# A hybrid attention kernel: x loaded in two parts, its first eight tiles' moments and powers taken ahead of the others

## The chip, the cores and the metric

The kernel runs on one core of a Trainium2 chip. The metric is the device time of one execution in microseconds. All engines of the core (TensorE, VectorE, ScalarE, GpSimd, SyncE) run their own instruction streams and wait for one another by semaphores.

## The reference

Three layers run one after the other over 16 sequences of 256 tokens with 256 channels; each normalises its input rows, and its result is added to the stream x.

```python
x   = layernorm(x);  qkv = x @ w_qkv.T + b_qkv          # 16 heads of 16
q,k = rope(q), rope(k);  att = softmax(causal(q k^T / 4)) v
x  += att @ w_out.T + b_out
# routed feed-forward: layernorm twice, signs, best cluster and route, a spline on 4 channels
x  += scatter(spline(x_slice))
# gated delta rule, 16 heads of 128: convolutions, silu, a state per sequence, a gate, Wo
x  += delta(layernorm(x)) @ Wo
# then the feed-forward once more
```

The change lies in the preparation of the first layer: for each row of x the mean and the variance, the variance plus 1e-5 raised to the power -1/2, and with both the normalised row `xn`.

## The kernel before

`stream` holds all of x in SBUF, 32 tiles of 128 rows (`TILES`), two to a sequence. Stage A (attention) goes sequence by sequence: `start()` prepares sequence 0 up to its rotation, then `body(0)`, a loop over the bodies 1 to 14, and `body(15)`. In a body each engine has its order written out by hand, and the next sequence is prepared in between. Later stages (feed-forward, the delta rule in 64 steps, feed-forward again) follow; the change doesn't touch them.

**SyncE (lines 378 to 403).** It issues, in this order: the biases; x in four quarters of eight tiles, all on the semaphore `loaded_x`; `w_qkv`, `w_out` and the tables of cosines and sines on `loaded_a`; then it waits for the split bias from GpSimd (`split_bias`), stores it in DRAM, waits for the store and loads it again as `bias_rows`, the fifth and last load on `loaded_a`. Behind that stand gamma, beta, the slopes (2 MB, broadcast) and the table of the routes.

**GpSimd (lines 644 to 684).** Its stream begins with an increment of each semaphore of three groups, then constants (identity, masks, memsets), then the split of the bias into three parts (lines 667 to 671), then the power over `rstd` (line 675), then a few more constants. From line 709 on a loop serves the feed-forward of one sequence after the other.

**VectorE (lines 1189 to 1208).** `all_moments` waits for all four quarters of x, then takes the eight tiles of each quarter in a loop of four rounds: eight `bn_stats`, eight `bn_aggr`, a copy into `moments`. One instruction adds eps for all 32 tiles (line 1201, signal `A["var"]`). Then VectorE waits for the power (`A["rstd"]`) and for `loaded_a`, and `normalised(0)` writes `xn` (line 1215). `start()` is the rotation of the two tiles of sequence 0 (`rope`, lines 1226 to 1233). In `body(0)` come twelve row minima of the scores (`minima`, line 1338), among them `normalised(1)`, `slope_signs` (line 1312, which waits for the slopes), the division by the row sums and the rotation for sequence 1.

**TensorE (lines 1736 to 1820)** waits for `loaded_a` at 80, all five loads, ahead of everything. Then it turns `xn` (line 1747), projects (bias at line 1751, weights at line 1753), turns the rotated queries and keys (line 1778), scores (lines 1811 and 1816), turns the probabilities (line 1826) and applies them (line 1841). **ScalarE** copies what TensorE has turned and takes the exponentials (line 908) behind the minima.

Of the kernel before, what the change touches and what calls it, by code (L numbers as in the profile page):

```python
# [14 lines left out]
ALU = mybir.AluOpType  # L15
# [6 lines left out]
TILES = SEQS * TPS  # L22
# [8 lines left out]
EPS = 1e-5  # L31
# [16 lines left out]
def past(count):  # L48


    return count + 1
# [47 lines left out]
def first(b):  # L99
    return isinstance(b, int) and b == 0  # L100
# [57 lines left out]
def program(nc, io):  # L158
    ctx = ExitStack()
    with ctx:  # L160
# [3 lines left out]
        def sem(name):  # L164
            return ctx.enter_context(nc.semaphore(name))
# [4 lines left out]
        stream = sb("stream", [P, TILES, C])  # L170
        ident = sb("ident", [P, P])
        ones_row = sb("ones_row", [1, P])
        half_neg = sb("half_neg", [P, TILES])
        moments = sb("moments", [P, TILES, 2])
        rstd = sb("rstd", [P, TILES])
        stats = sb("stats", [P, 8, 6])
# [7 lines left out]
        mom8 = sb("mom8", [P, 8, 2])  # L184
        pad = sb("pad", [P, 1])
# [12 lines left out]
        invT_dram = nc.dram_tensor("invT_scratch", [STEPS // BATCH, P, BLK * BLK], F32).ap()  # L198

        loaded_x = sem("loaded_x")  # L200
        loaded_a = sem("loaded_a")
        loaded_bias = sem("loaded_bias")
        split_bias = sem("split_bias")
# [2 lines left out]
        v_step = sem("v_step")  # L206
# [77 lines left out]
        def sc(name, shape, dt=F32):  # L284
# [68 lines left out]
        A = {k: sem("A_" + k) for k in (  # L353
            "xn", "xTp", "xT", "qkv", "rope", "v", "rotp", "qkT", "score", "low", "exp", "pT",
            "probT", "av", "att", "attTp", "attT", "yout", "res", "var", "rstd")}
# [22 lines left out]
        def _(sp):  # L378
            n = 4 * C // P
            sp.dma_start(bias[0:3 * C // n, :], io["b_qkv"].rearrange("(p n) -> p n", n=n)).then_inc(loaded_bias, 16)  # L380
            sp.dma_start(bias[3 * C // n:, :], io["b_out"].rearrange("(p n) -> p n", n=n)).then_inc(loaded_bias, 16)
            for g in range(4):
                n = TILES // 4
                sp.dma_start(stream[:, g * n:(g + 1) * n, :],
                             io["x"][g * n * P:(g + 1) * n * P, :].rearrange("(n p) c -> p n c", p=P)
                             ).then_inc(loaded_x, 16)
            sp.dma_start(w_qkv[:], io["w_qkv"].rearrange("(k p) n -> p k n", p=P)).then_inc(loaded_a, 16)
            sp.dma_start(w_out[:], io["w_out"].rearrange("(k p) n -> p k n", p=P)).then_inc(loaded_a, 16)
            sp.dma_start(cosT[:], io["cos"].rearrange("(j p) n -> p j n", p=P)).then_inc(loaded_a, 16)
# [2 lines left out]
            sp.dma_start(bias_dram.rearrange("k (p n) -> p k n", p=P), bias_part[:]).then_inc(stored_bias, 16)  # L392
            sp.wait_ge(stored_bias, 16)
            sp.dma_start(bias_rows[:], bias_dram).then_inc(loaded_a, 16)

            row = io["slopes"].rearrange("(a r) j k -> a (r j) k", a=1)
            sp.dma_start(gam[:], io["gamma"].rearrange("(a n) -> a n", a=1).broadcast_to([P, C])).then_inc(R["loaded"], 16)
# [244 lines left out]
        def _(pool):  # L642

            for signals in (A, R, Z):
                for signal in signals.values():
                    pool.sem_inc(signal, 1)
            ch = Chain(pool, p_step)
            ch.link(pool.memset(ident[:], 0.0))
            ch.link(pool.affine_select(out=ident[:], in_=ident[:], compare_op=ALU.not_equal, fill=1.0,
                                       base=0, pattern=[[-1, P]], channel_multiplier=1))  # L650
# [21 lines left out]
            n0 = ch.n  # L672
            pool.wait_ge(A["var"], past(1))
            pool.wait_ge(consts, 3)
            pool.tensor_tensor(rstd[:], rstd[:], half_neg[:], ALU.pow).then_inc(A["rstd"], 1)

            ch.link(pool.iota(ranki[:].rearrange("p (c i) -> p c i", c=CLUSTER), [[-P, CLUSTER], [-1, ROUTES // CLUSTER]],
                              base=0, channel_multiplier=0))
# [3 lines left out]
            ch.link(pool.memset(eps4[:], EPS))  # L682
            pool.memset(tiles0["run_min"][:], 2 * FAR).then_inc(R["cons"], 1)
            pool.memset(tiles0["run_nmax"][:], 2 * FAR).then_inc(R["cons"], 1)

            def scales(T, g, w):

# [168 lines left out]
            g, b, w = drained(STEPS + LAG_N)  # L856
# [328 lines left out]
        def _(dve):  # L1185
            ch = Chain(dve, v_step)
            base = 0

            def all_moments(eps_to, ready):

                with dve.Fori(0, TILES // 8) as t:
                    c = Chain(dve, v_step, base + 3 * t)
                    for i in range(8):
                        ins = dve.bn_stats(stats[:, i, :], stream[:, bass.ds(t * 8 + i, 1), :].rearrange("p a c -> p (a c)"))
                    c.link(ins)
                    dve.memset(pad[:], 0.0)
                    for i in range(8):
                        ins = dve.bn_aggr(mom8[:, i, :], stats[:, i, :])
                    c.link(ins)
                    c.link(dve.tensor_copy(moments[:, bass.ds(t * 8, 8), :], mom8[:]))  # L1200
                dve.tensor_scalar(rstd[:], moments[:, :, 1], EPS, None, ALU.add).then_inc(ready, 1)
                return base + 3 * (TILES // 8)

            dve.wait_ge(loaded_x, 64)
            base = all_moments(rstd, A["var"])
            dve.wait_ge(A["rstd"], past(1))
            dve.wait_ge(consts, 13)
            dve.wait_ge(loaded_a, 80)
            base_a = base
            PER_A = 4  # L1210

            def normalised(b):
# [104 lines left out]
            def residual_a(b):  # L1317
                dve.wait_ge(A["yout"], past(b + 1))
                x2 = stream[:, bass.ds(2 * b, 2), :].rearrange("p j c -> p (j c)")
                dve.tensor_tensor(x2, x2, bank[1][:], ALU.add).then_inc(A["res"], 1)  # L1320

            def body(b, more):
# [12 lines left out]
                def minima(u):  # L1335
                    hs, _ = unit(u)
                    dve.wait_ge(A["score"], past(UNITS * b + u + 1))
                    dve.tensor_reduce(row_min[:, u % 4, 0:len(hs)], bank[SCORE_BANKS[u % 4]][:].rearrange("p (h s) -> p h s", h=len(hs)),  # L1338
                                      AX.X, ALU.min).then_inc(A["low"], 1)
# [8 lines left out]
                minima(0), minima(1)  # L1348
                if not first(b):
                    residual_a(b - 1)  # L1350
                minima(2), minima(3)
                examined(0)
                minima(4), minima(5)
# [13 lines left out]
                weighted_values(1)  # L1367

            normalised(0)
            ch = Chain(dve, v_step, base_a)  # L1370

            def start():
                rope(0, 0, ch), rope(0, 1, ch)

            sequences(dve, start, body)
            residual_a(SEQS - 1)
# [890 lines left out]
```

## Time and profile before

| | us |
|---|---|
| median of 3 runs | 3299.02 (3291.29 to 3299.6) |
| the profiled execution | 3290.8 |
| its span, first to last instruction | 3288.9 |
| TensorE busy | 2928.9 (89%) |
| VectorE busy | 2503.2 (76%) |
| ScalarE busy | 2093.2 (64%) |
| GpSimd busy | 1808.7 (55%) |

The profile is of one execution. Its rows give the start of a piece of work in microseconds from the first instruction, its length, the engine (PE is TensorE, DVE VectorE, ACT ScalarE, POOL GpSimd, SPq the queue of SyncE), the line of the kernel, the operation, what it writes and reads, and in brackets how long the engine stood idle ahead of it and what ended that. A busy share over the whole span says little on the first 60 us, in which the engines wait for one another; those are read from the rows in order of time.

### The profile page before, as it was taken

To read this page: it belongs to the slowest core of one execution; us is meant where nothing else is said; L and a number is where in the kernel's file an instruction comes from. 1 tells how busy PE (TensorE), PEld (TensorE's weight loads), DVE (VectorE), ACT (ScalarE), POOL (GpSimd) and SP (SyncE) were. 2 spreads that over 40 slices of the span, in tenths; PEclk is the share of its full clock that TensorE was granted. 3 is DMA by queue.
4 is the path that set the end of the run, shared out by engine and by line. 5 is a ranking of instruction groups with operands and counts; after the bars stand their busy time and mean duration, and the time that the engine had idled before them with its cause. 6 is when DMAs were issued, how large, how long until landed. Compare 5 with 4: busy or idle time off the path is not lost.

```text
span 3288.9 us, 60848 instructions
## 1 busy us (share of the span) xinstructions
PE 2928.9 (89%) x19888; PEld 2424.0 (74%) x19888; DVE 2503.2 (76%) x6373; ACT 2093.2 (64%) x4556; POOL 1808.7 (55%) x1913
## 2 busy tenths in 40 slices
PE   4999999945669999999999999999999999987863
PEld 3777777734558888888888888888888888865652
DVE  4556665574668788788888888888888888889986
ACT  2555655523447777777777777777777777754531
POOL 1111111132677667676676767768676686766442
PEclk9999999957889999999999999999999999989985
DMA  2000000002575656746656566566666566543311
GB/s 94 1 0 0 0 0 0 1 26 74 162 201 165 194 181 176 208 142 200 199 165 197 159 195 194 163 195 177 181 188 184 174 176 196 162 131 91 102 34 51
DMA packets 572119, 422.72 MB, mean 129 GB/s; under 512 B 228691, under 2 KB 475219, under 8 KB 571734
## 3 DMA queue, kind: packets, MB, share of 16 engines
q1 hardware_dynamic: 571862, 419.51, 44.0%
q8 instruction: 135, 2.21, 0.3%
q14 instruction: 122, 1.00, 0.1%
HBM read 276.39 MB, written 143.01 MB: 128 GB/s over the span
## 4 chain that ended last, share of the span: by engine, by line
PE 73%; DVE 12%; POOL 7%; ACT 3%; issue 3%; DMA 1%; SPq 0%; DVEq 0%; POOLq 0%; ACTq 0%
PE bank L1987 25%; PE bank L2038 15%; PE bank L2135 6%; PE bank L1841 5%; POOL oT L805 4%; PE bank L2043 3%; PE bank L1753 3%; PE bank L1816 3%; PE bank L1826 3%; PE bank L2018 2%; PE bank L2026 1%; ACT oT L1092 1%; DVE acc L1534 1%; PE bank L1795 1%; PE bank L1811 1%
## 5 line engine op out<-in xcount | busy, mean ns | idle before, releaser
L772 POOL TENSOR_TENSOR acc<-acc,shifted 128x510 f32<-128x510 f32 x384 | 585.6, 1527 | 553.7 <-DVE acc L1534 550.5
L1534 DVE SCALAR_TENSOR_TENSOR acc<-bank,conv_w,acc 128x254 f32<-128x254 f32 (+1 forms) x1536 | 628.6, 471 | 98.5 <-ACT acc L1022 95.1
L1987 PE MATMUL bank<-x_k,w_kq 128*128 128x256 f32 x2048 | 503.6, 391 | 13.0 <-DMA x_k<-xT_scratch 8.9
L1020 ACT ACTIVATE shifted<-bank,conv_w 128x255 f32<-128x255 f32 x768 | 367.0, 478 | 217.9 <-issue 147.3
L1022 ACT ACTIVATE acc<-bank,conv_b,conv_w 128x256 f32<-128x256 f32 x768 | 439.9, 573 | 0.0
L1987 PEld LDWEIGHTS bank<-x_k,w_kq 128*128 128x128 f32 x2048 | 378.4, 194 | 80.8 <-issue 31.8
L789 POOL TENSOR_TENSOR inv<-inv,outer 128x30 f32<-128x30 f32 (+14 forms) x480 | 258.4, 538 | 37.6
L2135 PE MATMUL bank<-w_o,oT 128*128 128x256 f32 x1024 | 246.3, 385 | 33.5 <-POOL oT L805 33.5
L786 POOL TENSOR_TENSOR outer<-inv 128x30 f32<-128x30 f32 (+14 forms) x480 | 236.2, 492 | 30.6 <-DMA inv<-L_scratch 2.8
L1987 PE MATMUL bank<-x_g,w_g 128*128 128x256 f32 x1024 | 251.1, 389 | 0.0
L2018 PE MATMUL bank<-kq 128*128 128x256 f32 x1024 | 244.4, 382 | 5.1 <-ACT kq L1032 4.0
L2135 PEld LDWEIGHTS bank<-w_o,oT 128*128 128x128 f32 x1024 | 190.6, 191 | 77.8 <-issue 52.1
L689 POOL TENSOR_TENSOR frs<-fvar,half_neg 128x2 f32<-128x2 f32 (+1 forms) x27 | 26.2, 970 | 393.5 <-DVE fvar L1254 393.5
L805 POOL TENSOR_TENSOR oT<-oT,gT 128x512 f32<-128x512 f32 x128 | 205.6, 1625 | 63.2 <-ACT oT L1092 63.2
L1987 PE MATMUL bank<-x_v,w_v 128*128 128x256 f32 x1024 | 234.7, 381 | 3.4 <-DVE acc L1534 3.0
L1841 PEld LDWEIGHTS bank<-vx,probT 128*128 128x128 f32 x1536 | 189.1, 192 | 37.4 <-issue 31.0
L908 ACT ACTIVATE prob<-bank,row_min 128x256 f32<-128x256 f32 (+1 forms) x512 | 179.7, 446 | 55.3 <-DVE row_min L1338 55.3
L1046 ACT COPY vn<-bank 128x512 f32<-128x512 f32 x128 | 74.2, 586 | 219.1 <-PE bank L2026 219.0
L1557 DVE TENSOR_TENSOR LM<-bank,dec 128x512 f32<-128x512 f32 x256 | 164.3, 680 | 62.1 <-PE bank L2018 61.9
L1987 PEld LDWEIGHTS bank<-x_v,w_v 128*128 128x128 f32 x1024 | 189.2, 190 | 29.7 <-issue 7.0
L2018 PEld LDWEIGHTS bank<-kq 128*128 128x128 f32 x1024 | 187.2, 192 | 27.0 <-ACT kq L1032 5.7
L1987 PEld LDWEIGHTS bank<-x_g,w_g 128*128 128x128 f32 x1024 | 189.4, 195 | 23.8 <-issue 2.4
(235 smaller groups left out, 6539.9 us busy)
## 6 DMA issues: line engine op xcount, KB each, us to landing
abc<-decay_scratch SPq DMA_DIRECT2D x64, 512.0 KB, 6.0
q_scratch<-kq SPq DMA_DIRECT2D x64, 512.0 KB, 6.9
L_scratch<-LM SPq DMA_DIRECT2D x64, 512.0 KB, 3.5
M_scratch<-LM SPq DMA_DIRECT2D x64, 512.0 KB, 6.7
LTm<-L_scratch SPq DMA_DIRECT2D x64, 512.0 KB, 4.5
MTm<-M_scratch SPq DMA_DIRECT2D x128, 256.0 KB, 4.3
kqm<-q_scratch SPq DMA_DIRECT2D x64, 512.0 KB, 4.1
k_scratch<-knw SPq DMA_DIRECT2D x64, 258.0 KB, 4.8
```

Source lines behind the costliest of these rows:

```text
L772: pool.tensor_tensor(dst, dst, shifted[:, u % 2, :, 1:], ALU.add).then_inc(Z["sumk" if u < 4 else "sumv"], 1)
L786: pool.tensor_tensor(prod, block3[:, 0:t, t:t + 1].broadcast_to([P, t, w]), block3[:, t:t + 1, t + 1:].broadcast_to([P, t, w]), ALU.mult). ...
L789: pool.tensor_tensor(block3[:, 0:t, t + 1:], block3[:, 0:t, t + 1:], prod, ALU.add).then_inc(Z["cut"], 1)
L805: pool.tensor_tensor(oT[:, c], oT[:, c], gT[ph % 2][:, :, c * P:(c + 1) * P], ALU.mult).then_inc(Z["oG"], 1)
L1020: act.activation(shifted[:, u % 2, i % 2, 1:], pj[:, 0:SEQ - 1], ACT.Copy, scale=conv_w[:, kind, bass.ds(head, 1), TAPS - 2:TAPS - 1].rear ...
L1022: act.activation(acc[:, kind, i], pj, ACT.Identity, scale=conv_w[:, kind, bass.ds(head, 1), TAPS - 1:TAPS].rearrange("p a b -> p (a b)"), ...
L1534: dve.scalar_tensor_tensor(out=acc[:, kind, i, t:], in0=pj[:, 0:SEQ - t], scalar=wcol, in1=acc[:, kind, i, t:], op0=ALU.mult, op1=ALU.add) ...
L1841: mm = pe.matmul(bank[(3, 1)[j]][:, h * (HD + 1):(h + 1) * (HD + 1)], probT[:, u % 4, (m * (j + 1) + st) * P:(m * (j + 1) + st + 1) * P], ...
L1987: mm = pe.matmul(dst[:, i * SEQ:(i + 1) * SEQ], w[:, k, head * DK:(head + 1) * DK], x[:, k, :], start=(k == 0), stop=(k == CT - 1))
L2018: mm = pe.matmul(dst[:, (i % 2) * 2 * P:(i % 2 + 1) * 2 * P], kq[:, i, c, 0, :], kq[:, i, c].rearrange("p a t -> p (a t)"), start=True, st ...
L2038: mm = pe.matmul(dst[:, i * P:(i + 1) * P], lhsT[:, i], rhs[:, i], start=True, stop=True)
L2135: mm = pe.matmul(bank[7][:, c * C:(c + 1) * C], oT[:, c, i], w_o[:, i], start=(i == 0), stop=(i == HG - 1))
```

## The change

x is loaded in two parts. The first quarter stays where it was; the other three move behind `bias_rows` on SyncE's queue and signal a semaphore of their own, `loaded_rest`. VectorE's loop over the four quarters becomes straight code: the moments of the first eight tiles and their eps, `normalised(0)`, the moments of the second eight after `loaded_rest`, the first rotation, the moments of the third and fourth eight, and one eps for the last 24 tiles. GpSimd's power over 32 columns becomes one over 8 columns in the old place and one over 24 behind its last constants. In `body(0)` VectorE waits for the second power ahead of its third minima.

```diff
+        loaded_rest = sem("loaded_rest")
...
-            for g in range(4):
+            def load_x(g, signal):
                 n = TILES // 4
                 sp.dma_start(stream[:, g * n:(g + 1) * n, :],
                              io["x"][g * n * P:(g + 1) * n * P, :].rearrange("(n p) c -> p n c", p=P)
-                             ).then_inc(loaded_x, 16)
+                             ).then_inc(signal, 16)
+
+            load_x(0, loaded_x)
...
             sp.dma_start(bias_rows[:], bias_dram).then_inc(loaded_a, 16)
+            for g in range(1, 4):
+                load_x(g, loaded_rest)
...
-            pool.tensor_tensor(rstd[:], rstd[:], half_neg[:], ALU.pow).then_inc(A["rstd"], 1)
+            pool.tensor_tensor(rstd[:, 0:8], rstd[:, 0:8], half_neg[:, 0:8], ALU.pow).then_inc(A["rstd"], 1)
...
+            pool.wait_ge(A["var"], past(2))
+            pool.tensor_tensor(rstd[:, 8:], rstd[:, 8:], half_neg[:, 8:], ALU.pow).then_inc(A["rstd"], 1)
...
-            dve.wait_ge(loaded_x, 64)
-            base = all_moments(rstd, A["var"])
+            dve.wait_ge(loaded_x, 16)
+            moments_of(0, 0)
+            dve.tensor_scalar(rstd[:, 0:8], moments[:, 0:8, 1], EPS, None, ALU.add).then_inc(A["var"], 1)
             dve.wait_ge(A["rstd"], past(1))
             dve.wait_ge(consts, 13)
-            dve.wait_ge(loaded_a, 80)
...
             normalised(0)
-            ch = Chain(dve, v_step, base_a)
+            dve.wait_ge(loaded_rest, 48)
+            moments_of(1, 3)
+            dve.wait_ge(loaded_a, 80)
+            ch = Chain(dve, v_step, 6)

             def start():
                 rope(0, 0, ch), rope(0, 1, ch)
+                moments_of(2, 8)
+                moments_of(3, 11)
+                dve.tensor_scalar(rstd[:, 8:], moments[:, 8:, 1], EPS, None, ALU.add).then_inc(A["var"], 1)
...
                 minima(0), minima(1)
                 if not first(b):
                     residual_a(b - 1)
+                if first(b):
+                    dve.wait_ge(A["rstd"], past(2))
                 minima(2), minima(3)
```

`moments_of(t, count)` is one round of the old loop written out: eight `bn_stats`, eight `bn_aggr` and the copy, each handed on by `v_step`.

SyncE's queue at the start, before (`stream<-in_x x4` are the quarters of x):

```order
L384 DMA stream<-in_x 128x8x256 x4
L387 DMA w_qkv<-in_w_qkv 128x2x768
L388 DMA w_out<-in_w_out 128x2x256
L389 DMA cosT<-in_cos 128x2x8
L390 DMA sinT<-in_sin 128x2x8
L392 DMA bias_scratch<-bias_part 128x3x8 [waits split_bias]
L394 DMA bias_rows<-bias_scratch 3x1024 [waits stored_bias]
L397 DMA gam<-in_gamma 128x256
L398 DMA bet<-in_beta 128x256
L399 DMA selr<-in_slopes 128x4096
```

and in the changed kernel:

```order
L385 DMA stream<-in_x 128x8x256
L390 DMA w_qkv<-in_w_qkv 128x2x768
L391 DMA w_out<-in_w_out 128x2x256
L392 DMA cosT<-in_cos 128x2x8
L393 DMA sinT<-in_sin 128x2x8
L395 DMA bias_scratch<-bias_part 128x3x8 [waits split_bias]
L397 DMA bias_rows<-bias_scratch 3x1024 [waits stored_bias]
L385 DMA stream<-in_x 128x8x256 x3
L402 DMA gam<-in_gamma 128x256
L403 DMA bet<-in_beta 128x256
L404 DMA selr<-in_slopes 128x4096
```

Three quarters of x moved past the weights and past two waits, to the place ahead of gamma, beta and the slopes.

VectorE from the end of the moments to the first minima, before (the loop of four rounds stands ahead of these rows):

```order
L1201 TENSOR_SCALAR rstd<-moments 128x32
L1215 TENSOR_SCALAR xn<-stream,moments,rstd 128x256 [waits loaded_a,A_xTp,consts,A_rstd]
L1215 TENSOR_SCALAR xn<-stream,moments,rstd 128x256 [waits A_xTp]
L1226 TENSOR_TENSOR rope_t<-bank,cosT 128x256 [waits A_qkv]
```

and in the changed kernel, from the normalised tiles to the rotation, and from its end to the third minima:

```order
L1219 TENSOR_SCALAR xn<-stream,moments,rstd 128x256 [waits A_xTp]
L1200 BN_STATS stats<-stream 128x6 [waits loaded_rest]
L1200 BN_STATS stats<-stream 128x6 x7
L1202 MEMSET pad 128x1 [waits v_step]
L1204 BN_AGGR mom<-stats 128x2 x8
L1206 COPY moments<-mom 128x16 [waits v_step]
L1230 TENSOR_TENSOR rope_t<-bank,cosT 128x256 [waits A_qkv,loaded_a,v_step]
```

```order
L1237 TENSOR_TENSOR rot<-rope_t 128x32x8
L1200 BN_STATS stats<-stream 128x6 x8
L1202 MEMSET pad 128x1 [waits v_step]
L1204 BN_AGGR mom<-stats 128x2 x8
L1206 COPY moments<-mom 128x16 [waits v_step]
L1200 BN_STATS stats<-stream 128x6 [waits v_step]
L1200 BN_STATS stats<-stream 128x6 x7
L1202 MEMSET pad 128x1 [waits v_step]
L1204 BN_AGGR mom<-stats 128x2 x8
L1206 COPY moments<-mom 128x16 [waits v_step]
L1385 TENSOR_SCALAR rstd<-moments 128x24 [waits v_step]
L1342 TENSOR_REDUCE row_min<-bank 128x4 [waits A_score] x2
L1342 TENSOR_REDUCE row_min<-bank 128x4 [waits A_score,A_rstd]
```

One set of eight tiles stands now between the normalised tiles and the rotation, two sets between the rotation and the minima, and the third minima carry the wait for the second power.

## Rows read from the trace of the kernel before

**Rows 1.** The chain of waits: start us, us, what.
```profile
4.61 11.87 DMA stream<-in_x
```

**Rows 2.** The instructions in order of time, SyncE's queue: start us, us, what.
```profile
19.70 0.37 SPq L392 DMA_DIRECT2D bias_scratch<-bias_part  x1
22.29 0.31 SPq L394 DMA_DIRECT2D bias_rows<-bias_scratch  x1
```

**Rows 3.** Tile stream (issue times in ns), and DMA issues with us to landing.
```profile
L384 SPq DMA_DIRECT2D stream<-in_x x4: 420/1194/2758, 1.7 to 4.6; - x4
...
DMA to landing us min/median/max: 5.7/9.5/11.9
...
selr<-in_slopes SPq DMA_DIRECT2D x1, 2048.0 KB, 8.0
...
bet<-in_beta SPq DMA_DIRECT2D x1, 128.0 KB, 5.0
...
bias_scratch<-bias_part SPq DMA_DIRECT2D x1, 6.0 KB, 2.6
```

**Rows 4.** In order of time, 16 to 39 us: VectorE and GpSimd.
```profile
16.73 2.71 DVE L1194 BATCH_NORM_STATS2 stats<-stream 128x6 f32 x8 [16.73 <-DMA stream<-in_x]
...
19.48 0.19 POOL L671 CAST bias_part<-bias_rest 128x8 bf16<-128x8 f32 x1
...
20.26 0.17 DVE L1200 COPY moments<-mom 128x16 f32 x1
...
33.12 0.18 DVE L1201 TENSOR_SCALAR rstd<-moments 128x32 f32<-128x32 f32 x1 [0.22 <-DVE moments L1200]
33.38 5.44 POOL L675 TENSOR_TENSOR rstd<-rstd,half_neg 128x32 f32<-128x32 f32 x1 [13.71 <-DVE rstd L1201]
```

**Rows 5.** In order of time, 39 to 70 us: TensorE, VectorE and ScalarE.
```profile
39.75 1.08 PE L1747 MATMUL bank<-ident,xn 128*128 128x128 f32 x4 [39.75 <-DVE xn L1215]
...
47.20 0.42 DVE L1226 TENSOR_TENSOR rope_t<-bank,cosT 128x256 f32<-128x256 f32 x1 [7.60 <-PE bank L1753]
...
55.54 1.29 DVE L1338 TENSOR_REDUCE row_min<-bank 128x4 f32<-128x512 f32 x2 [3.83 <-PE bank L1816]
...
56.27 2.17 ACT L908 ACTIVATE prob<-bank,row_min 128x128 f32<-128x128 f32 x8 [0.29 <-DVE row_min L1338]
...
56.57 1.16 PE L1816 MATMUL bank<-kT,qT 64*128 64x128 f32 x16
...
57.66 0.66 PE L1826 MATMUL bank<-ident,prob 128*128 128x128 f32 x4
57.76 1.29 DVE L1338 TENSOR_REDUCE row_min<-bank 128x4 f32<-128x512 f32 x2 [0.93 <-PE bank L1816]
...
58.84 1.14 ACT L908 ACTIVATE prob<-bank,row_min 128x128 f32<-128x128 f32 x4
...
59.30 1.13 PE L1816 MATMUL bank<-kT,qT 64*128 64x256 f32 x8
...
65.71 4.41 DVE L1312 TENSOR_REDUCE pk<-selr 128x256 f32<-128x4096 f32 x1
```

**Rows 6.** Lines 689 and 734, powers on GpSimd: ns min/median/max, first and last start.
```profile
L689 POOL TENSOR_TENSOR frs<-fvar,half_neg x27: 706/708/2060, 99.3 to 3205.1; 128x2 f32<-128x2 f32 x22, 128x4 f32<-128x4 f32 x5
...
L734 POOL TENSOR_TENSOR rstd<-rstd,half_neg x8: 1007/1254/1921, 718.2 to 760.9; 128x4 f32<-128x4 f32 x8
```

**Rows 7.** Busy us (instructions) of PE, PEld, DVE, ACT, POOL, granted clock, DMA share, GB/s.
```profile
10.00:12.00 2.00, 0.00 (x0) 0.00 (x0) 0.00 (x0) 0.00 (x0) 0.00 (x0) 1.00 1.10 351
```

**Rows 8.** The same for TensorE alone, 762 to 772 us: busy us, clock, DMA share, GB/s.
```profile
762.00:763.00 1.00, 0.01 (x1) 1.00 0.70 99
...
764.00:765.00 1.00, 0.00 (x0) 0.53 0.00 0
...
767.00:768.00 1.00, 1.00 (x4) 0.50 0.36 143
...
771.00:772.00 1.00, 1.00 (x20) 1.00 0.00 0
```

More of the change, by code:

```diff
@@ L1187, in _, with moments_of @@
             base = 0
[L1189 to L1202, printed above, removed]
-            dve.wait_ge(loaded_x, 64)
-            base = all_moments(rstd, A["var"])
+            def moments_of(t, count):
+                c = Chain(dve, v_step, count)
+                for i in range(8):
+                    ins = dve.bn_stats(stats[:, i, :], stream[:, t * 8 + i, :])
+                c.link(ins)
+                dve.memset(pad[:], 0.0)
+                for i in range(8):
+                    ins = dve.bn_aggr(mom8[:, i, :], stats[:, i, :])
+                c.link(ins)
+                c.link(dve.tensor_copy(moments[:, t * 8:(t + 1) * 8, :], mom8[:]))
+            dve.wait_ge(loaded_x, 16)
+            moments_of(0, 0)
+            dve.tensor_scalar(rstd[:, 0:8], moments[:, 0:8, 1], EPS, None, ALU.add).then_inc(A["var"], 1)
             dve.wait_ge(A["rstd"], past(1))
             dve.wait_ge(consts, 13)
-            dve.wait_ge(loaded_a, 80)
-            base_a = base
+            base_a = 3 * (TILES // 8)
             PER_A = 4
```

## The prediction

> **What bounds the kernel now.** I read the chain of waits first, from the start: it opens with the load of x, which is still under way 16.5 us into the span, and from there to the first projection one engine waits for the other [rows 1, 4, 5]. So the preparation is paid in full, and what the reader is to see next is who holds it. SyncE issues the four quarters of x, then the weights, and only at 19.70 and 22.29 the round trip of the split bias [rows 2]. The quarters land in the order of their issue: the first 5.7 us after 1.7, at 7.4, the last 11.9 us after 4.61, at 16.5, so (16.5 - 7.4) / 3 = 3.0 us for one [rows 3]. VectorE then takes four sets of eight tiles from 16.73 to 33.12, 4.1 us a set; GpSimd raises 32 columns to a power in 5.44 us [rows 4]. The tiles of the first sequence are normalised behind that, TensorE starts at 39.75, the first rotation runs on VectorE from 47.20 to 51.71 (55.54 less the 3.83 of waiting), and the first row minima start at 55.54 [rows 5]. From there stage A is a dense chain of TensorE, ScalarE and VectorE; a shift at 55 us is handed on: the next long piece, the reduction of the slopes on VectorE at 65.71 [rows 5], follows the minima in program order.
>
> **Part 1, the first eight tiles.** Their quarter lands at 7.4 as now. The set takes 16.73 to 20.43 for its operations [rows 4] and some 0.2 for the last handover, 3.9 us, so VectorE is through at 11.6 with the added eps. That is worth nothing by itself: GpSimd issues its constants and the bias split in program order and ends them at 19.67 [rows 4], and the power stands behind them. A power of 2 columns took 0.71, of 4 columns 1.25 [rows 6], of 32 columns 5.44 [rows 4]; the line through 2 and 32 columns, 0.158 us a column, gives 1.7 us for 8 (bounds 1.25 and 5.44). It ends at 21.4, and TensorE could have its tiles 0.9 us behind that, as now (38.82 to 39.75), at 22.3. TensorE however waits for all five loads of stage A before its first transpose, the last of them the bias rows, issued at 22.29 [rows 2]; their landing isn't shown, so I take the 2.6 us of the store ahead of it: 24.9 (bounds nothing and the 5.0 us of the slower small table [rows 3], 22.3 to 27.3). TensorE starts 14.8 us earlier than now. With its intervals of now the first projection ends at 47.20 - 14.8 = 32.4.
>
> **Part 2, the other three quarters, moved behind the bias on SyncE's queue.** This is the dear one. They are issued from 22.6 on, where the bias rows' issue ends, instead of from 2.1. With the pace of now, 5.7 us for the first and 3.0 for each of two more, the last lands at 34.4. VectorE waits for all three ahead of its second set, and behind that wait stand the first rotation and all minima. Bounds: 3.15 MB at the 351 GB/s of the load now [rows 7] and no latency at all, 31.6; and, if the slopes and the two small tables queued behind (2.36 MB) take turns with x, 5.5 MB at this rate, 15.7 us, plus the 2.7 us of latency that the first quarter had over 3.0: 41.0. I take 34.4, because it is the same queue with the same transfers and the weights queued right behind them. The tables that move behind x are wanted at 65.71 only [rows 5]; the slopes land 8.0 us after their issue now [rows 3], and by some 42 then: hidden, and uncovered only beyond 20 us more.
>
> The Trainium skill (DMA: Bandwidth & Descriptors, section "Queues, rings and completion order") says that each DMA engine takes descriptors in ring order, but that a later one may finish its write first, so that completion isn't first in, first out. By its first half x lands at 34.4 as the rows above have it; the second half is a warning for the late end, 41.0.
>
> **Part 3, VectorE from there.** Second set 34.6 to 38.5, the projection (32.4) being ready: here 6 us of TensorE's lead are lost. Rotation 4.51 us as now, to 43.0 instead of 51.71. Then the third and fourth set and the sum with eps, 2 x 3.9 + 0.2, all on VectorE's queue ahead of the minima: to 51.1. Meanwhile TensorE and ScalarE turn and score; that took 3.83 us from the rotation's end to the minima [rows 5], so the scores are there at 46.8, or at 50.7 if all of it took twice as long: hidden either way. First minima at 51.1 instead of 55.54, 4.4 us earlier.
>
> **Part 4, the new wait.** The third minima wait for the power of 24 columns: 0.71 + 22 x 0.158 = 4.2 us (bounds 3.2 and 5.44), from 51.2 to 55.4. Behind it on VectorE are all later minima, and behind these ScalarE's exponentials. So these minima come at 55.45 instead of 57.76, and their exponentials, 0.73 behind as for the first, at 56.2 instead of 58.84 [rows 5]: 2.65 us earlier, not 4.4.
>
> **Part 5, TensorE's rate after its pause.** TensorE's second scores end 2.2 us behind its first now (55.5 to 57.73 [rows 5]), so at 49.0 then, or by about 50.5 if it runs at half rate for a part. From there it has nothing to do until 53.25: 51.1, the 0.73 us to the exponentials and the 1.39 from these to the transposes of probabilities [rows 5]. Later in this trace the granted clock stood at 1.00 (2.4 GHz) when TensorE went idle at 762.0, was at 0.53 in the slice from 764 on, at 0.50 (1.2 GHz) in the busy slice from 767, and at 1.00 again from 771 [rows 8]. If it falls here too, the 2.77 us from those transposes to the end of the next scores (57.66 to 60.43) become up to 5.5, as four transposes took 1.08 right after the long idle and take 0.66 at 57.66 [rows 5]: the scores end at 58.5 or so, 1.9 us earlier. If not, they end at 56.0, 4.4 earlier, ScalarE's third exponentials with 2.65 are behind that, and what these have of slack now lies between: some 3.4. The pause is so near to what made the clock fall there that I weigh both, and take **2.4 us**.
>
> **Sum.** Nothing later in the program is changed, so the span becomes 3288.9 - 2.4 = 3286.5, and the profiled execution's 3290.8 us become 3288.4. The three timed runs were 3291.3, 3299.0 and 3299.6: two levels some 8 us apart, the profiled run on the lower one, the median on the upper. Against the median the time is 3299.0 - 2.4 = 3296.6 us. About 0.3%, 9.9 us, is what a measurement here can tell from no change; the gain is a quarter of that.
>
> **Rivals.** (a) Slower: x's last quarter late. If the slopes take turns with it, the second set starts at 41.2, the chain behind is 6.6 us later than in my sum, and the third minima come at 62.0 instead of 57.76: the 2.4 gained become 4.2 lost, 3303.2 against the median. It decides from a landing at 36.8 on. For it: both are in flight at once. Against it: the four quarters now land in order at 3.0 us each with the weights behind them. 0.08. (b) TensorE keeps its rate: 3.4 us, 3295.6. For it: the pause may be shorter, if the transposes run fast; against it: the projection ends near 37.2 and the rotation comes at 40.8, so TensorE has paused there already. 0.2. (c) The change does nothing: GpSimd's power for 24 columns costs the 5.44 of 32, and the bias rows or x are 1 us late: 3298.8. 0.12. (d) The level of the runs: the same 2.4 us, but the median of the changed kernel falls on the lower level, 3291.3 - 2.4 = 3288.9, 10.1 us under the time before. For it: two of the four executions shown lie there. 0.25, and some two thirds of that, with a gain over 2.2, read as faster.
>
> **How the numbers follow.** The forecast, upper level and a gain of 1.5 to 3, has 0.35. The range takes in the lower level with a gain of up to 5 (the earliest landing of x): 3291.3 - 5 = 3286; and at the top rival (a), 3303.2. Faster by over 0.3% is that part of (d): 0.17. Slower by over 0.3% would need 3308.9, beyond the late end of every bound, so only (a) on a level that no run here shows: 0.03. Within: 0.80.
>
> **What would show it.** In the new profile: TensorE's first transposes near 25 us (part 1); the second set of moments waiting for x until near 34.6 (part 2; past 37 rival (a) holds); first minima near 51 and third near 55.5 with VectorE idle for GpSimd's power in between (parts 3, 4); four transposes of probabilities at 1.1 or 0.66 us and the granted clock near 53 us (part 5); the slopes' reduction near 63.3 instead of 65.71, waiting for no load. A first rotation that waits for the projection instead of for x, or stage A that ends as late as before in spite of an earlier start, would make the prediction wrong.

## The result and the profile after

| | before | after |
|---|---|---|
| median of 6 runs each, us | 3296.07 (3291.29 to 3299.6) | 3282.57 (3278.57 to 3283.7) |
| ratio, 95% interval | | 0.9961 (0.995 to 0.9972) |
| profiled execution, us | 3290.8 | 3282.32 |
| its span, us | 3288.9 | 3280.5 |
| TensorE, VectorE, GpSimd busy, us | 2928.9, 2503.2, 1808.7 | 2930.4, 2502.4, 1810.0 |

The changed kernel is faster by 0.39%, and its time lies 3.4 us below the low end of the range. No engine has noticeably less to do; what changed is who waits.

**The start.** The instructions in order of time, changed kernel, first 62 us (start us, us, engine and line, operation, and in brackets the idle time ahead and what ended it):

```profile
19.64 1.65 POOL L680 TENSOR_TENSOR rstd<-rstd,half_neg 128x8 f32<-128x8 f32 x1
21.33 0.74 DVE L1219 TENSOR_SCALAR xn<-stream,moments,rstd 128x256 f32<-128x256 f32 x2 [10.24 <-POOL rstd L680]
...
22.64 2.72 SPq L385 DMA_DIRECT2D stream<-in_x  x3
...
23.91 1.11 PE L1759 MATMUL bank<-ident,xn 128*128 128x128 f32 x4 [23.91 <-DMA bias_rows<-bias_scratch]
...
34.56 2.71 DVE L1200 BATCH_NORM_STATS2 stats<-stream 128x6 f32<-128x256 f32 x8 [12.50 <-DMA stream<-in_x]
...
38.20 0.42 DVE L1230 TENSOR_TENSOR rope_t<-bank,cosT 128x256 f32<-128x256 f32 x1
...
42.45 2.71 DVE L1200 BATCH_NORM_STATS2 stats<-stream 128x6 f32<-128x256 f32 x8
...
46.08 2.71 DVE L1200 BATCH_NORM_STATS2 stats<-stream 128x6 f32<-128x256 f32 x8
...
49.80 1.28 DVE L1342 TENSOR_REDUCE row_min<-bank 128x4 f32<-128x512 f32 x2
...
49.98 4.18 POOL L691 TENSOR_TENSOR rstd<-rstd,half_neg 128x24 f32<-128x24 f32 x1 [27.03 <-DVE rstd L1385]
...
53.96 2.08 PE L1828 MATMUL bank<-kT,qT 64*128 64x256 f32 x8
...
54.19 1.29 DVE L1342 TENSOR_REDUCE row_min<-bank 128x4 f32<-128x512 f32 x2 [3.11 <-POOL rstd L691]
...
54.92 1.14 ACT L915 ACTIVATE prob<-bank,row_min 128x128 f32<-128x128 f32 x4 [1.75 <-DVE row_min L1342]
...
61.54 4.41 DVE L1316 TENSOR_REDUCE pk<-selr 128x256 f32<-128x4096 f32 x1
```

Against [rows 5], TensorE starts at 23.91 instead of 39.75, the first minima at 49.80 instead of 55.54, the third, which wait for the second power, at 54.19 instead of 57.76, and the reduction of the slopes at 61.54 instead of 65.71. Of TensorE's lead of 15.8 us, 4.2 us arrive. VectorE waits 12.50 us for x, and of the lead only 9.0 us are left at the first rotation (38.20 instead of 47.20). The two sets ahead of the minima leave 5.7 of these, and the wait for the second power 3.6.

**A second place, which the forecast did not have.** From 61.54 to the end of the span the changed kernel is another 4.2 us shorter. The two traces run apart at the preparation of the delta rule, between two scans (`gam_row`): from the slopes to the first scan both take 682.9 us, and from the second scan to the end 2508.5 and 2508.6, but between the starts of the two scans lie 31.84 us before and 27.50 after. I call this time the stretch. There VectorE normalises tiles in groups of four (`cxn`, line 1463 before, 1475 after), GpSimd gives each group its power (line 734, 741), and behind the last power GpSimd fills two tiles with zeros (`BDT` and `BDN`, line 739, 746). Before, in order of time:

```profile
759.59 2.42 PE L1941 MATMUL bank<-cxT,w_ab 128*32 128x256 f32 x8
...
760.90 1.01 POOL L734 TENSOR_TENSOR rstd<-rstd,half_neg 128x4 f32<-128x4 f32 x1 [3.23 <-DVE rstd L1455]
761.10 5.19 DVE L1463 TENSOR_SCALAR cxn<-stream,moments,rstd 128x256 f32<-128x256 f32 x8 [0.27 <-issue]
761.86 0.96 POOL L739 MEMSET BDT<- 128x1024 f32 x1
...
762.75 0.96 POOL L739 MEMSET BDN<- 128x1024 f32 x1
...
765.05 1.97 PE L1911 MATMUL bank<-ident,cxn 128*128 128x128 f32 x8 [3.04 <-DVE cxn L1463]
...
766.95 3.62 PE L1941 MATMUL bank<-cxT,w_ab 128*32 128x256 f32 x8
```

and after:

```profile
755.41 3.62 PE L1953 MATMUL bank<-cxT,w_ab 128*32 128x256 f32 x8
...
756.56 4.88 DVE L1475 TENSOR_SCALAR cxn<-stream,moments,rstd 128x256 f32<-128x256 f32 x8
...
756.73 1.26 POOL L741 TENSOR_TENSOR rstd<-rstd,half_neg 128x4 f32<-128x4 f32 x1 [3.24 <-DVE rstd L1467]
...
757.79 1.05 POOL L746 MEMSET BDT<- 128x1024 f32 x1
...
758.79 1.09 POOL L746 MEMSET BDN<- 128x1024 f32 x1
...
758.96 1.39 PE L1923 MATMUL bank<-ident,cxn 128*128 128x128 f32 x8
...
760.28 1.91 PE L1953 MATMUL bank<-cxT,w_ab 128*32 128x256 f32 x8
```

The same eight normalisations by themselves, line 1463 before (ns min/median/max):

```profile
L1463 DVE TENSOR_SCALAR cxn<-stream,moments,rstd x8: 400/404/2211, 761.1 to 765.9; 128x256 f32<-128x256 f32 x8
```

and line 1475 after:

```profile
L1475 DVE TENSOR_SCALAR cxn<-stream,moments,rstd x8: 401/412/1172, 756.6 to 761.0; 128x256 f32<-128x256 f32 x8
```

Before, VectorE sits idle for 0.27 us ahead of the group ("issue": for nothing that the profile shows). The memsets begin 0.76 us behind its first normalisation, and one normalisation takes 2.21 us instead of 0.41. TensorE waits 3.04 us, and the eight products behind take 3.62 us, at the granted clock of 0.50 that [rows 8] show, instead of 1.91. After, VectorE has no such idle time, and the memsets begin 1.23 us behind, when the fourth normalisation is already under way. The first four take their 0.41 us; of the last four, three are slowed, to 0.97 and 1.11 us beside the memsets and 1.17 beside a copy that GpSimd makes behind them, and TensorE runs on. I call the long normalisation and TensorE's wait for it the collision.

The Trainium skill ("SBUF — State Buffer", section "Who interferes with whom") says that VectorE's `tensor_scalar` can take a port pair that it shares with GpSimd, and that whoever issues first has it for the whole instruction while the other is blocked. The rows agree in the blocking: 2.21 us are about one normalisation and both memsets, 0.41 + 0.96 + 0.96 = 2.33. In the order they differ, if the start of a record is taken for the issue: this normalisation, the third, began at 761.75, 0.11 us ahead of the first memset, and still it waited, and for two.

### The profile page after: what moved, and what is told of

It is laid out like the page before. It is cut to its first block, busy times and chain, and to the rows that moved or that the text cites. A ratio compares the mean times of both kernels' runs of the same rounds, so it can differ in the third digit from the quotient of the medians.

```text
span 3280.5 us, 60794 instructions
## 1 busy us (share of the span) xinstructions
PE 2930.4 (89%) x19888; PEld 2424.4 (74%) x19888; DVE 2502.4 (76%) x6374; ACT 2093.4 (64%) x4556; POOL 1810.0 (55%) x1914
## 3 DMA queue, kind: packets, MB, share of 16 engines
q8 instruction: 135, 2.21, 0.3%
## 4 chain that ended last, share of the span: by engine, by line
PE 73%; DVE 12%; POOL 7%; issue 3%; ACT 3%; DMA 1%; SPq 0%; POOLq 0%; DVEq 0%; ACTq 0%
PE bank L1999 25%; PE bank L2050 15%; PE bank L2147 6%; PE bank L1853 5%; POOL oT L812 4%; PE bank L2055 3%; PE bank L1828 3%; PE bank L1765 3%; PE bank L1838 3%; PE bank L2030 2%; PE bank L2038 1%; ACT oT L1099 1%; DVE acc L1546 1%; PE bank L1807 1%; PE bank L1823 1%
```

## The experiments

Theory C: what the time gained beyond the start is the collision, which the change undoes by accident. Rival S: it is spread between executions. For the start: A, it is held by GpSimd's bias split and by x; B, by TensorE's rate. Two numbers are read from each profile: the start of the slopes' reduction (65.71 before, 61.54 after), and the stretch between the two scans. The texts put on record ahead of the runs use other letters: in e1 to e4, A is that the memsets hold up the normalisation (as in C), by chance of timing, and B that they have no part in it; in e5 and e9, P is that the place of the group in VectorE's stream decides whether it comes late, and Q that the start does.

**e1, e2: both kernels once more, unchanged.**

> The kernel before, unchanged, against itself, for a second profile and the spread of its runs. Both theories: ratio 1.000 within 0.002. Theory A (4.2 us of the change's gain lie at the start and the other 4.2 of the two profiles between 757 and 772 us, where GpSimd's memsets of the block matrices meet VectorE's normalisation of the delta rule by chance of timing): the stretch from the last scan's end at 753 us to the first matmul of the delta rule at 794 is of unequal length in different executions, by 3 to 5 us. Theory B (that stretch is always as in the first profile of before, and the change itself shortens it): within 0.3 us of the first profile, 753.06 to 793.85, 40.8 us.

> The changed kernel again, for a second profile. Both theories: ratio 0.996, start of the slopes' reduction at 61.5 us within 0.3. Theory A: the stretch from the scan's end to the first matmul of the delta rule (748.88 to about 785.9 in the first profile, 37 us) can come out at 37 or at 41. Theory B: 37 again.

e1 gave a ratio of 1.0 (0.999 to 1.0011), e2 0.9971 (0.9961 to 0.9982): some 9.6 us of 3294 instead of the 12.8 that the first comparison gave. The starts came again (65.97 and 61.47), and so did 2210 ns for a normalisation of e1 and none over 1.2 us in e2, with stretches of 29.12 and 27.41. So e1 repeats the collision, but with a stretch 2.7 us shorter than the first profile's, which neither theory of its text had (0.3 us at most, or 3 to 5). Its TensorE, in order of time:

```profile
757.60 3.62 PE L1941 MATMUL bank<-cxT,w_ab 128*32 128x256 f32 x8
...
763.06 1.10 PE L1911 MATMUL bank<-ident,cxn 128*128 128x128 f32 x8 [1.84 <-DVE cxn L1463]
764.09 1.91 PE L1941 MATMUL bank<-cxT,w_ab 128*32 128x256 f32 x8
```

Here the products ahead took 3.62 us instead of 2.42, so that TensorE waited only 1.84 us for the same long normalisation, and the granted clock was 1.00 behind it: the products took 1.91 us, not 3.62.

**e3, e4: GpSimd waits for the last normalisation ahead of its memsets**, in the kernel before (e3) and in the changed one (e4).

```diff
             pool.wait_ge(R["res"], past(FSTEPS))
+            pool.wait_ge(Z["xn"], past(FSTEPS))
             for m in (BDT, BDN):
```

> The kernel before with one wait more: GpSimd starts its memsets of the block matrices only when VectorE has normalised the last four tiles for the delta rule. Theory A (the memsets hold up VectorE's normalisation there): no normalisation longer than 0.45 us in that stretch, TensorE's pause of 3.0 us ahead of 765 us gone, 4 us less than before, ratio 0.9988. Theory B (memsets have no part in it): within 0.5 us of before, ratio 1.000, long normalisations still there.

> The changed kernel with the same wait. Theory A: within 1 us of the changed kernel (its first profile had TensorE go on without a pause there), ratio 0.996, and the difference to the fenced kernel before is the start's 4.2 us alone, 0.13%. Theory B: as the changed kernel, and 8.4 us under the fenced kernel before.

e3: 0.9978 (0.9968 to 0.9988), 7.2 us, with the start as before (65.53) and a stretch of 26.61; 4 us were expected. Its eight normalisations, line 1464:

```profile
L1464 DVE TENSOR_SCALAR cxn<-stream,moments,rstd x8: 407/408/415, 760.9 to 763.2; 128x256 f32<-128x256 f32 x8
```

The 0.27 us of idle time are still there, and the long normalisation is gone: the memsets make it, not the idle time, and one wait in a part that the change does not touch is worth most of what the change is. e4 missed: 0.998 (0.997 to 0.999) where the changed kernel's 0.996 was expected, though its stretch was short, 26.24. The wait adds nothing where the collision is gone already; whether it costs a little there stays open, since the intervals of e2 and e4 overlap.

**e5: only the loop of four rounds written out**, all else as before.

```diff
-                with dve.Fori(0, TILES // 8) as t:
...
+            for t in range(4):
+                moments_of(t, 3 * t)
```

> The kernel before with the loop over the four quarters written out, loads, power and order as before (VectorE's later instructions stand 38 places further on). The loop's rounds took 4.15 us, the written-out sets of the changed kernel 3.64: the power starts 4 x 0.5 = 2.0 us earlier, the slopes' reduction at 63.7 instead of 65.7. Theory P adds the collision's end, 27.5 us between the scans, and 6 to 8 us less in all, ratio 0.9977; theory Q: 2.0 us alone, 0.9994.

The eps came at 31.06 instead of 33.12: rounds follow each other at 3.64 us (16.52, 20.16 and 23.79) instead of 4.1. The slopes started at 64.43, so 1.3 us of these 2.1 arrived. But the ratio was 0.9974 (0.9965 to 0.9982), 8.6 us. The stretch was 27.50, as in the changed kernel: writing out a loop at the start had moved all later code of VectorE by 38 instructions, and the collision was gone 700 us later.

**e9: nothing but 40 more instructions at the head of VectorE's stream**, waits on a semaphore that is long past, on the kernel before (80 waits, two to an instruction).

```diff
+            for _ in range(80):
+                dve.wait_ge(loaded_bias, 32)
```

> The kernel before with 40 more waits at the head of VectorE's stream (on the biases' load, which has landed long before x, so they cost nothing on the path); every later instruction of VectorE stands 40 places further on, as in the changed kernel, and the start is the old one. Theory P (the place of an instruction in VectorE's stream decides whether it comes 0.27 us late, and at the delta rule's seventh normalisation that lateness lets GpSimd's memsets run into it): slopes' reduction at 65.7 us as before, no idle 0.27 us ahead of that normalisation, none of 2.2 us, 27.5 us between the two scans instead of 29 to 32, 4 to 6 us less in all, ratio 0.998 to 0.9988. Theory Q (the lateness is a matter of what the start leaves behind): idle 0.27 us and 2.2 us as before, ratio 1.000.

0.9988 (0.9979 to 0.9997), 4.0 us faster with 0.8 us of start lost (66.48). No idle time ahead of the group, a stretch of 26.24, and line 1465:

```profile
L1465 DVE TENSOR_SCALAR cxn<-stream,moments,rstd x8: 401/412/1174, 761.5 to 766.0; 128x256 f32<-128x256 f32 x8
```

So with the group 40 places further on in VectorE's stream and nothing else changed, the 0.27 us are gone, and with them the collision. Why an instruction at one place is issued 0.27 us late, no run shows.

**e10, e11: the collision put back into the changed kernel**, by one (e10) or three (e11) handovers of a tiny memset ahead of the seventh group. The edit of e11:

```diff
+                if s == FSTEPS - 2:
+                    for k in range(3):
+                        dve.memset(pad[:], 0.0).then_inc(a_step, 1)
+                        dve.wait_ge(a_step, k + 1)
```

> The changed kernel with a tiny memset and its handover ahead of the delta rule's seventh normalisation, some 0.25 us of lateness put in by hand. If lateness there is what lets GpSimd's memsets run into the normalisation: a normalisation of 2 us, TensorE's pause behind it, 29 to 32 us between the scans instead of 27.5, 2 to 6 us more than the changed kernel, ratio 0.998 to 0.9995. If not: 27.8 us and 0.3 us more, ratio 0.997.

> The changed kernel, with three handovers of a tiny memset on VectorE ahead of the last group of four normalisations but one in the delta rule's preparation; one handover held VectorE up by only 0.14 us in the run before, in which the memsets of GpSimd began 0.97 us behind the first normalisation and only the fourth was slowed. Theory (the memsets slow the group if they begin while its third normalisation is about to start): VectorE is 0.36 us or more late, the memsets begin 0.75 us or less behind the first normalisation, the third takes some 2.2 us instead of 0.41, TensorE waits some 3 us ahead of its transposes, the stretch between the two scans becomes 29 to 32 us instead of 27.5, and the time is 3 to 5 us over the changed kernel's: ratio 0.998 to 0.9985 to the kernel before. Rival (what the changed kernel gained beyond its start is spread between executions): the stretch stays at 27.5 to 27.9 and the ratio at 0.997.

e10 did not do what it should: the memsets began 0.97 us behind the first normalisation, of the first four only the fourth was slowed, to 1.13 us, the stretch was 27.10, and the ratio 0.9972 (0.9962 to 0.9982). e11, in order of time:

```profile
757.04 1.01 POOL L741 TENSOR_TENSOR rstd<-rstd,half_neg 128x4 f32<-128x4 f32 x1 [3.24 <-DVE rstd L1467]
...
757.27 5.15 DVE L1479 TENSOR_SCALAR cxn<-stream,moments,rstd 128x256 f32<-128x256 f32 x8
758.00 0.96 POOL L746 MEMSET BDT<- 128x1024 f32 x1
...
761.19 1.97 PE L1927 MATMUL bank<-ident,cxn 128*128 128x128 f32 x8 [2.99 <-DVE cxn L1479]
...
763.08 3.62 PE L1957 MATMUL bank<-cxT,w_ab 128*32 128x256 f32 x8
```

The memsets begin 0.73 us behind, one normalisation takes 2.17 us, TensorE waits 2.99 us, and the stretch is 31.90. The ratio is 0.9995 (0.9985 to 1.0004): nearly all of the gain is taken back, 8 to 11 us against the changed kernel's two comparisons and so more than the 3 to 5 that were expected. That is more than the collision accounts for (some 5.3 us at most, see below the table); the start's gain is nearly gone too in this profile, 0.7 us, and by the interval the whole gain can be up to 4.9 us, so how the sum divides stays open.

**e6, e7, e12: the start.** e6 is the changed kernel with the other three quarters of x issued ahead of SyncE's wait for the split bias. e7 has besides the second set of moments ahead of VectorE's wait for the first power, and the other two behind `normalised(0)`. e12 is the changed kernel with x as it is, but GpSimd's 124 increments of the semaphores of the later stages moved from the head of its stream to behind the constants. The first piece below belongs to e6 and e7, the others to e12:

```diff
+            for g in range(1, 4):
+                load_x(g, loaded_rest)
             sp.wait_ge(split_bias, 1)
...
-            for signals in (A, R, Z):
-                for signal in signals.values():
-                    pool.sem_inc(signal, 1)
+            for signal in A.values():
+                pool.sem_inc(signal, 1)
...
+            for signals in (R, Z):
+                for signal in signals.values():
+                    pool.sem_inc(signal, 1)
             pool.wait_ge(A["var"], past(2))
```

> The changed kernel with the other three quarters of x issued ahead of the wait for the split bias, right behind the weights; nothing else differs. x lands by 18 us, so VectorE takes the second set behind the normalised tiles, from 22.1 to 25.8, and the rotation waits for the projection at 31.2 instead of x. First minima at 43.6, third at 48, slopes' reduction at 55.3 instead of 61.5: 6.2 us less than the changed kernel, ratio 0.995. Rival (x isn't what the rotation waits for in the changed kernel): within 1 us of it, 0.997.

> As the one with x early, and all four sets of moments taken while TensorE waits or projects: the second ahead of the normalised tiles, the third and fourth behind them, ahead of the rotation, so that the second power runs beside the rotation. Rotation from 31.3 to 36.3, first minima 3.8 us behind at 40.1, no wait for the power at the third; slopes' reduction at 50.3: 11 us less than the changed kernel, 5 less than with x early alone, ratio 0.9937. Rival (the sets ahead of the minima cost nothing, TensorE's scores are the later ones): as with x early alone.

> The changed kernel, with GpSimd's increments of the later stages' semaphores (groups R and Z) moved from the head of its stream to behind the constants, ahead of the wait for the last 24 tiles. Theory (the start is held by GpSimd: its increments hold the bias split, this the store, and this the three quarters of x): store issued at 9.7 instead of 19.71, x from 12.7, second set of moments at 24.6 instead of 34.56, first minima at 39.8 instead of 49.80, third minima at 44.2 instead of 54.19, slopes at 51.5, or at 55 if TensorE's granted clock stays at 0.50 for 9 us as in one run before; the time some 10 us under the changed kernel's, ratio 0.993 to 0.995 to the kernel before. Rival (x is held by the transfers ahead of it, not by its issue): second set no earlier than 30, slopes at 57 or later, ratio 0.9955 to 0.9965.

e6: 0.9959 (0.9944 to 0.9975), slopes at 55.88 (55.3 expected). e7: 0.9941 (0.9928 to 0.9953), slopes at 50.31 (50.3 expected). In both the first rotation waits for the projection, no longer for x. e12: 0.9947 (0.9934 to 0.9961), slopes at 52.28 (51.5 expected). Its rows in order of time:

```profile
9.67 0.37 SPq L395 DMA_DIRECT2D bias_scratch<-bias_part  x1
...
25.43 2.71 DVE L1202 BATCH_NORM_STATS2 stats<-stream 128x6 f32<-128x256 f32 x8 [11.97 <-DMA stream<-in_x]
...
45.06 1.29 DVE L1344 TENSOR_REDUCE row_min<-bank 128x4 f32<-128x512 f32 x2 [3.11 <-POOL rstd L693]
...
52.28 4.41 DVE L1318 TENSOR_REDUCE pk<-selr 128x256 f32<-128x4096 f32 x1
```

The store of the bias is issued at 9.67 instead of 19.70 [rows 2], so 124 increments held it for 10.0 us, 0.08 each, and x and all else moved with it. For the start, A holds; the second set came 0.8 us later than expected, since the bias rows were issued 3.4 us behind the store (9.67 to 13.11), not 2.6 as before.

**e8: a version that takes both,** the few increments first, x behind the bias as in the changed kernel, the second set of moments behind the first rotation, and the third and fourth in VectorE's pauses at the end of `body(0)`, so that the second power is first needed for the third sequence.

```diff
             def start():
                 rope(0, 0, ch), rope(0, 1, ch)
+                dve.wait_ge(loaded_rest, 48)
+                moments_of(1, 0, a_step)
...
+                if first(b):
+                    moments_of(2, 3, a_step)
```

> The changed kernel with the start's other waits taken out: GpSimd increments only the semaphores of attention ahead of its constants (the other two groups behind the first power, so that the bias split ends some 10 us earlier), the second set of moments stands behind the rotation, the third and fourth in VectorE's pauses at the end of the first body, and the wait for the second power ahead of the normalisation in the later bodies. Power at 11, TensorE's first transposes at 13.7 instead of 23.9, rotation at 20.9 instead of 38.2 waiting for the projection, first minima at 29.3, slopes' reduction at 39.5 instead of 61.5: 22 us less than the changed kernel, ratio 0.990. Rival (the moments put into the first body delay its minima): up to 7 us of that given back by the first residual sum.

3261.11 us (3256.13 to 3266.28), ratio 0.9914 (0.9898 to 0.9929), the fastest of all (0.990 and slopes at 39.5 expected). In order of time:

```profile
14.52 1.09 PE L1763 MATMUL bank<-ident,xn 128*128 128x128 f32 x4 [14.52 <-DVE xn L1221]
...
22.05 0.42 DVE L1232 TENSOR_TENSOR rope_t<-bank,cosT 128x256 f32<-128x256 f32 x1 [7.67 <-PE bank L1769]
...
31.05 1.29 DVE L1344 TENSOR_REDUCE row_min<-bank 128x4 f32<-128x512 f32 x2 [0.39 <-PE bank L1832]
...
41.22 4.41 DVE L1318 TENSOR_REDUCE pk<-selr 128x256 f32<-128x4096 f32 x1
```

No wait for x stands any more between the first tile and the minima, which start 24.5 us earlier than before.

**All runs together.** The gain is 3294 us by 1 less the ratio; the start's part is 65.71 less the start of the slopes' reduction in the kernel's profile; the last column is what the start leaves.

| kernel | longest of the eight normalisations, us | stretch, us | gain, us | of it start | rest |
|---|---|---|---|---|---|
| e1, as before | 2.21 | 29.12 | 0.0 | -0.3 | 0.3 |
| e11 | 2.17 | 31.90 | 1.6 | 0.7 | 0.9 |
| e3 | 0.42 | 26.61 | 7.2 | 0.2 | 7.0 |
| e9 | 1.17 | 26.24 | 4.0 | -0.8 | 4.8 |
| e5 | 1.17 | 27.50 | 8.6 | 1.3 | 7.3 |
| after, e2 | 1.17 | 27.50, 27.41 | 12.8, 9.6 | 4.2, 4.2 | 8.6, 5.4 |
| e10 | 1.17 | 27.10 | 9.2 | 0.8 | 8.4 |
| e4 | 0.41 | 26.24 | 6.6 | 4.3 | 2.3 |
| e6, e7 | 1.17 | 27.42, 27.27 | 13.5, 19.4 | 9.8, 15.4 | 3.7, 4.0 |
| e12, e8 | 1.17 | 27.45, 27.34 | 17.5, 28.3 | 13.4, 24.5 | 4.1, 3.8 |

With the long normalisation the rest is within 1 us of nothing; without it, it is 2.3 to 8.6 us in eleven comparisons, 5.4 in the mean. Theory C holds against S. The stretch itself shows some 4 us of it (30.95 in the mean of the kernel before, e1 and e11, 27.1 in the others); where the other 1 to 2 us lie is not settled, and each rest carries an interval of about 3 us either way.

What the collision costs goes with TensorE's granted clock when it comes. Where the products ahead of it took 2.4 to 2.6 us, the stretch is 31.84 and 31.90 with the long normalisation (before, e11) and 26.24 to 27.10 without (e3, e4, e9, e10): some 5.3 us. Where they took 3.62, at the lower clock, it is 29.12 with (e1) and 27.27 to 27.50 without (the seven others): 1.7 us, which one execution shows.

A single execution cannot show this price in its total time. From the slopes to the first scan the profiles take 678.0 to 687.4 us (e8, which moves work there, apart) and from the second scan to the end 2508.4 to 2515.2, with and without the collision; the profiled executions of e5 and e9 (3290.39 and 3291.81 us) are no faster than that of the kernel before, although their stretches are short. The gains are differences of medians, while the start's part is read from one execution, and differs by 3.5 us between executions of the same start.

## Why the prediction was wrong

**Part 1, right.** GpSimd's power ended at 21.3 (21.4 forecast), and TensorE started at 23.91, waiting for the bias rows (24.9).

**Part 2, right.** x was there at 34.56 (34.6), so neither the end 31.6 nor 41.0, and rival (a), which needed a landing past 36.8, fell. It landed at the pace of before, although the slopes and the small tables were queued right behind. With the page "DMA: Bandwidth & Descriptors" of the Trainium skill that I had set beside it, the landing agrees by its first half, order; its warning on late writes showed nothing here.

**Part 3, a size.** One set, written out, took 3.64 us (34.56 to 38.20), not the 3.9 that I had taken from a round of the loop; the rotation took 4.25, since its second half no longer waited for the projection as it did in the 4.51. That makes first minima at 49.80 instead of 51.1.

**Part 4, right.** The power over 24 columns took 4.18 us (4.2), and the third minima, 1.3 us earlier with the sets, came at 54.19 (55.45).

**Part 5, right in kind, but not one number.** TensorE's granted clock did fall, and how long it stayed down differed between executions. TensorE alone in the changed kernel (stretch, us, busy us and matmuls, granted clock, DMA share, GB/s):

```profile
52.00:54.00 2.00, 1.63 (x12) 0.76 0.00 0
54.00:56.00 2.00, 2.00 (x10) 0.50 0.03 8
56.00:58.00 2.00, 2.00 (x19) 0.88 0.00 0
```

and in e10, whose code is the same up to the delta rule:

```profile
54.00:56.00 2.00, 2.00 (x9) 0.50 0.04 8
...
60.00:62.00 2.00, 2.00 (x10) 0.50 0.00 0
62.00:64.00 2.00, 2.00 (x10) 0.52 0.00 0
64.00:66.00 2.00, 2.00 (x21) 1.00 0.00 0
```

0.50 is 1.2 GHz and 1.00 is 2.4. In the first the slopes' reduction starts at 61.54, 4.2 us earlier than before; in e10 at 64.95, 0.8 earlier. Of five profiles with this start (the changed kernel, e2, e4, e10, e11) three are of the first kind and two of the second, 2.8 us in the mean. The forecast of 2.4 is near this mean, and no execution shows it. Rival (b), TensorE at its full rate, is thereby out, and so is (c), that nothing comes of it.

**Sum, the step that failed.** It said: "Nothing later in the program is changed, so the span becomes 3288.9 - 2.4 = 3286.5". No later line is changed, but a later time is: VectorE's code stands 40 instructions further on, and with that a collision at 761 us was gone, worth some 5.4 us by the table (3.9 of them seen in the stretches), about twice what the start gives (2.8 in the mean). So the gain was 12.8 us, and 9.6 in e2, where the sum had 2.4. That the change does something far from its place was not among the rivals, and no bound of mine covered it. [rows 8] show the very place, TensorE idle from 762 to 765 with its clock falling; I read it for the clock and did not ask what TensorE waited for.

**Rival (d) and the levels.** I took the runs of before for two levels 8 us apart, and put the forecast on the upper one, 3299. In a later comparison 35 runs of the kernel before lie all over 3288.42 to 3302.45, with no gap over 2.8 us, and its medians were 3291.88 to 3296.07. There are no two levels; of the 14.0 us between the forecast 3296.6 and the result, 2.9 are that (3299.0 less 3296.07).

## What to carry over

Where an edit changes the length of an engine's code, look at later stages for waits of a few us that depend on which of two engines comes first by a quarter of a microsecond; an experiment that only pads the code tells the edit's own worth from such an accident. Then mend the accident where it is: here one wait ahead of two memsets gave 0.22% by itself. And at a start in which engines wait for each other, look at what a queue holds ahead of the first useful instruction: 124 increments of semaphores that nobody yet needed held the start for 10 us, more than twice what the change itself gained there.

## What was not expected of the hardware

A normalisation of 128x256 on VectorE took 0.41 us alone, 0.97 and 1.11 beside memsets of 128x1024 on GpSimd and 1.17 beside a copy of that size in the order that the changed kernel has, and 2.21 where it began 0.11 us ahead of the first of two memsets: then it waited for both. In e11 it began 0.08 us ahead (757.92 to 758.00) and took 2.17. Where the memset began 0.25 us behind the start of a normalisation (757.54 to 757.79 in the changed kernel), that one took its 0.41. In e10 one began 0.002 us ahead of the first memset and took 1.13: it waited for that memset alone. So the order of the starts does not tell how long the wait is.

After the same wait of TensorE the granted clock stayed at 0.50 for some 3 us in three profiles (the changed kernel, e2, e4) and for some 10 in two (e10, e11).

VectorE issued one group 0.27 us late in every profile in which it stood where it does in the kernel before (before, e1, e3), and on time in those in which it had moved by 38 to 40 instructions (the changed kernel, e5, e9). Its cause is open.
